# The place of the product with V in TensorE's order, and of the maxima's copy in ScalarE's

## The diff under test

TensorE's order in a unit was: burst, first chunk, score pair, turned maxima, second chunk. It becomes: first chunk, score pair, burst, second chunk, turned maxima. The table of the bursts' units moves two of three bursts one unit later, and with them what is placed by them (the copy of the sums and its turn). The ring of banks is dealt out in the new order. ScalarE copies the turned maxima behind the two exponentials of the unit, no longer ahead of them. No instruction is added or taken away.

```diff
-        BURST_IN_8 = (4, 7, 9)
+        BURST_IN_8 = (5, 7, 10)
...
                 out += chunks[:1]
+                out += chunks[1:]
                 out += [("maxima", p - back, hl) for hl, back in due(at_m, k) if live(p, back)]
-                out += chunks[1:]
...
# ScalarE, in each unit
-                    for hl, back in due(at_m, k):
-                        if not live(p, back):
-                            continue
-                        h = GH * (p - back) + hl
-                        act.wait_ge(s_mtp, h + 1)
-                        wait_pos(act, s_ex, h)
-                        nc.scalar.copy(mT[MROW:MROW + MR, :],
-                                       bk(turn_bank(hl, p - back))[MROW:MROW + MR, 0:P]).then_inc(s_mtc, 1)
                     for c, back in due(at_chunk, k):
...
                         nc.scalar.activation(et_sb[b % NET][:, hl, :], bank, ACT.Exp).then_inc(s_expB, 1)
+                    for hl, back in due(at_m, k):
+                        if not live(p, back):
+                            continue
+                        h = GH * (p - back) + hl
+                        act.wait_ge(s_mtp, h + 1)
+                        wait_pos(act, s_ex, h)
+                        nc.scalar.copy(mT[MROW:MROW + MR, :],
+                                       bk(turn_bank(hl, p - back))[MROW:MROW + MR, 0:P]).then_inc(s_mtc, 1)
...
# TensorE, in each unit
-                    pieces(p, u, k)
                     todo = due(at_chunk, k)
                     chunk(p, u, *todo[0])
...
                         ins.then_inc(s_S, 1)
+                    pieces(p, u, k)
+                    for c, back in todo[1:]:
+                        chunk(p, u, c, back)
                     for hl, back in due(at_m, k):
...
                                          start=True, stop=True).then_inc(s_mtp, 1)
-                    for c, back in todo[1:]:
-                        chunk(p, u, c, back)
```

## The program it belongs to

```python
x = content                                  # (4, 1024, 256) f32
x = x + layernorm(attention(layernorm(x)))   # 16 heads of 16
x = x + layernorm(mixture(layernorm(x)))     # 8 experts, 2 per token
# attention, for each of 4 * 16 = 64 heads:
scores = Q @ K.T / sqrt(16)                  # 1024 x 1024
alpha = softmax(scores, axis=-1)             # over all keys
alpha = where(tril, alpha, 0)                # masked after the softmax
Y = alpha @ V
```

## Where the time went without the edit

| what | us |
|---|---|
| median of three runs | 1498.85 |
| lowest and highest run | 1496.71, 1498.89 |
| span of the profiled execution | 1495.5 |
| TensorE busy | 1389.6 |
| VectorE busy | 902.5 |
| ScalarE busy | 806.5 |
| GpSimd busy | 624.6 |

### Profiler output for the unedited kernel

One profiled execution on the slowest core, in us unless ns is written; L12 is line 12 of the kernel. 1 busy time (PEld: TensorE's weight loads), 2 busy tenths in 40 slices (PEclk: granted clock), 3 DMA queues, 4 the chain that ended last, 5 costly groups with the idle time before them and its releaser, 6 DMA issues.

```text
span 1495.5 us, 28704 instructions
## 1 busy us (share of the span) xinstructions
PE 1389.6 (93%) x9774; PEld 829.9 (55%) x9775; DVE 902.5 (60%) x1710; ACT 806.5 (54%) x1757; POOL 624.6 (42%) x749
## 2 busy tenths in 40 slices
PE   6888999999999999999999987999999999999990
PEld 3444333333333333333333334999999999999980
DVE  4587888888888898889988978741111111111115
ACT  4554777778788888888788885311111111111114
POOL 3234444544455544544455522333333333333325
PEclk9999999999999999999999998999999999999995
DMA  3665732112220223113232233666666666666647
GB/s 124 161 160 133 254 43 43 24 21 43 43 43 7 38 43 43 27 17 43 43 45 56 80 120 121 173 175 184 187 183 176 179 180 180 188 184 175 178 113 228
DMA packets 100406, 166.85 MB, mean 112 GB/s; under 512 B 12400, under 2 KB 67568, under 8 KB 100304
## 3 DMA queue, kind: packets, MB, share of 16 engines
q1 hardware_dynamic: 86672, 146.87, 36.8%
q0 software_dynamic: 13632, 18.69, 7.8%
HBM read 130.76 MB, written 34.77 MB: 111 GB/s over the span
## 4 chain that ended last, share of the span: by engine, by line
PE 73%; DVE 16%; issue 5%; POOL 2%; ACT 2%; DMA 2%; SPq 0%; POOLq 0%; DVEq 0%; ACTq 0%
PE ps L1277 17%; PE ps L1293 16%; PE ps L1177 12%; PE ps L1335 11%; DVE negmax L1793 9%; PE ps L1149 9%; PE ps L1142 2%; PE ps L1105 2%; DVE wfc L1767 1%; POOL wfc L878 1%; PE ps L1266 1%; POOL x L740 1%; DMA arena<-qk_parts 1%; ACT yx L893 1%; PE ps L1114 1%
## 5 line engine op out<-in xcount | busy, mean ns | idle before, releaser
L1793 DVE TENSOR_REDUCE negmax<-ps 128x1 f32<-128x1024 f32 x512 | 605.5, 1216 | 112.8 <-PE ps L1335 112.6
L986 ACT ACTIVATE wfc<-ps 128x512 f32<-128x512 f32 x768 | 430.3, 597 | 136.5 <-PE ps L1149 130.1
L1038 ACT ACTIVATE wfc<-ps 128x512 f32<-128x512 f32 x142 | 84.8, 597 | 423.5 <-PE ps L1277 423.5
L1277 PEld LDWEIGHTS ps<-yx,wfc 128*128 128x128 f32 x2272 | 265.8, 193 | 3.9 <-issue 0.6
L1277 PE MATMUL ps<-yx,wfc 128*128 128x128 f32 x2272 | 267.1, 276 | 0.0
L1293 PE MATMUL ps<-arena,wfc 128*128 x1136 | 257.2, 379 | 0.1
L800 POOL TENSOR_TENSOR wfc<-wfc,causal 128x512 f32<-128x512 f32 x128 | 162.4, 1269 | 227.2 <-issue 97.9
L866 POOL DMA_INDIRECT expert_out<-wfc,rt x71 | 112.8, 1589 | 299.9 <-DVE wfc L1729 289.3
L1293 PEld LDWEIGHTS ps<-arena,wfc 128*128 128x128 f32 x1136 | 210.4, 190 | 26.2 <-issue 0.6
L1335 PE MATMUL ps<-arena 96*128 96x512 bf16 x704 | 212.2, 383 | 12.6 <-DVE negmax L1793 9.1
L1149 PE MATMUL ps<-arena 120*128 120x512 bf16 x528 | 193.1, 386 | 2.7 <-ACT wfc L986 1.6
(11 more groups left out here) (212 smaller groups left out, 1270.7 us busy)
## 6 DMA issues: line engine op xcount, KB each, us to landing
wfc<-in_L_ffn_w_fc SPq DMA_DIRECT2D x71, 1024.0 KB, 5.3
arena<-qk_parts SPq DMA_DIRECT2D x132, 128.0 KB, 5.5
qk_parts<-x SPq DMA_DIRECT2D x32, 384.0 KB, 2.8
arena<-in_L_ffn_w_proj SPq DMA_DIRECT2D x8, 1024.0 KB, 8.3
wfc<-qk_parts SPq DMA_DIRECT2D x60, 128.0 KB, 5.1
expert_out<-rt SPq DMA_DIRECT2D x3, 1408.0 KB, 11.3
yx<-in_L_attn_content SPq DMA_DIRECT2D x8, 512.0 KB, 4.3
x<-in_L_attn_content SPq DMA_DIRECT2D x1, 4096.0 KB, 15.4
```

The costliest lines, as they stand in the source:

```text
L986: nc.scalar.activation(et_sb[b % NET][:, hl, :], bank, ACT.Exp).then_inc(s_expB, 1)
L1038: nc.scalar.activation(hidT[s][:, 4 * hf:4 * hf + 4, :], bk(1 + hf).rearrange("p (c t) -> p c t", c=4), ACT.Gelu).then_inc(s_ge, 1)
L1277: ins = nc.tensor.matmul(bk(1 + hf)[:, c * P:(c + 1) * P], w1[s][:, kc * FF + (4 * hf + c) * P:kc * FF + (4 * hf + c + 1) * P], xsT[:, kc, :],
L1793: nc.vector.tensor_reduce(negmax[:, hl % 2, i:i + 1], ps[:, 2 * (k % 2):2 * (k % 2) + 2, :], AX.XY, ALU.max, negate=True).then_inc(s_max, 1)
```

## On the chip

The kernel needs nearly the same time, 0.14% more.

| | median us | ratio to before, 95% interval |
|---|---|---|
| before | 1497.72 | |
| after | 1500.03 | 1.0014 (1.0008 to 1.0021) |

The change costs 0.14%: 2.3 us where a gain of some 18 us was forecast. Both medians are of 20 runs. The profiled execution of after has a span of 1496.9 us, with 1389.4 us of TensorE busy, 902.6 of VectorE, 786.0 of ScalarE and 624.9 of GpSimd.

A forecast was written before the change was run, and what follows sets the result against it. VectorE's row maxima were taken to set the attention stage's pace, with TensorE arriving late. Some 19 us of VectorE's 112.6 us of waits given back, less about 1 us for the later last burst, made 1481 us, range 1456 to 1500 us.

The forecast's parts named there:

- the same work stands between two score pairs as before: TensorE's order: two transposed scores and one burst stand between two score pairs, before and after; only TensorE's waiting place moves.
- the second transposed score waits ahead of the burst for ScalarE, and this wait will run under the burst: TensorE, second transposed score: its waits for a free bank, 16.1 and 13.7 us in 200 us, run under the burst.
- the sixth of VectorE's 112.6 us given back: VectorE's waits for score pairs, 112.6 us: a sixth, some 19 us, was taken as given back.
- the maxima's turn behind the second score: TensorE: the turn waits 7.1 us in 200 us for GpSimd and would no longer hold up the second transposed score.
- The way to the other side: ScalarE's three banks run dry, its 31.2 us of waits grow by half: about 1510 us; slower by over 0.2%, chance 0.18.
- the table: Bursts a unit later: the 3.3 us wait for the sums' copy gets one unit more; the last burst costs about 1 us.

## Looking back

### Why the prediction was wrong

**The main cause.** The new order ends TensorE's waits for VectorE at the score pairs and puts about as much waiting for ScalarE in their place, so the kernel took 1500.03 us where it had taken 1497.72. From 200 to 800 us, first of before, then of after (us in total, times, longest):

```profile
PEld ps L1335 <- DVE negmax L1793: 41.8, 97, 0.9
...
PE ps L1335 <- DVE negmax L1793: 9.9, 31, 0.5
```

```profile
PE ps L1149 <- ACT wfc L978: 10.4, 58, 0.2
...
PEld ps L1334 <- DVE negmax L1793: 1.8, 9, 0.2
PE ps L1149 <- ACT ps L973: 1.7, 8, 0.2
```

By the matmuls, whose ends are modelled, the pairs' 9.9 us for VectorE are gone, and the transposed scores wait 10.4 + 1.7 us for ScalarE where they had no such row. The weight loads' 41.8 us overlap the 9.9 us and are not added to them. Such idle times tell who waits for whom, and not the time: in the kernel with the maxima moved alone, 5.5 us faster, the pairs' matmuls have 16.0 us of them.

The new waits come about as follows: with the burst straight behind the score pair, ScalarE gets no transposed score for 0.43 + 1.21 = 1.64 us by the chain's pieces (pair and burst), where it had been 1.21 us (the burst alone). Its waits for TensorE in these 600 us went from 98.8 + 2.9 us in 174 waits to 96.5 + 39.9 us in 150 waits, on average from 0.58 to 0.91 us. It then has a row of exponentials to catch up on, and TensorE, which has three banks for them, waits there.

That it is ScalarE's time that takes the gain back is shown by two kernels in which, from the second group on, each exponential covers half its columns: 1491.51 us in the old order, 1469.26 us in the new. The new order is 22.3 us ahead there, and 2.3 us behind with full exponentials.

**Right: the same work stands between two score pairs as before.** The order in the program shows it. What the prediction did not say is that the pairs themselves waited for VectorE and would stop doing so.

**Wrong: the second transposed score waits ahead of the burst for ScalarE, and this wait will run under the burst.** This is the step that failed. The 16.1 and 13.7 us in 200 us were idle times of the weight load of that score, and nearly all of them lay under matmuls that were still running. The matmuls of that line, first of before, then of after, with their idle time last:

```profile
L1149 PE MATMUL ps<-arena 120*128 120x512 bf16 x528 | 193.1, 386 | 2.7 <-ACT wfc L986 1.6
...
L1149 PE MATMUL ps<-wfc 120*128 120x512 bf16 x240 | 88.0, 383 | 0.7 <-ACT wfc L986 0.3
```

```profile
L1149 PE MATMUL ps<-arena 120*128 120x512 bf16 x528 | 187.2, 384 | 12.8 <-ACT wfc L978 8.1
...
L1149 PE MATMUL ps<-wfc 120*128 120x512 bf16 x240 | 85.4, 383 | 7.5 <-ACT wfc L978 4.4
```

Before, they were idle for 2.7 + 0.7 us in the whole kernel, and the chain of waits from 240 to 800 us has no step of ScalarE. There was hardly a wait for ScalarE to hide. After the change there is one: 12.8 + 7.5 us (rough, as the ends are modelled), and ScalarE is on the chain for 12.4%.

**Wrong: the sixth of VectorE's 112.6 us given back.** VectorE waits 113.2 us after; nothing came back. The sixth was a choice with no row behind it. With the exponentials halved VectorE's wait is 108.7 us in the old order and 85.4 us in the new, and the new order is 22.3 us faster. So the whole change holds a gain of about the size that was forecast (19 us), but not while ScalarE needs its full time. VectorE's wait alone does not measure it either: with the long exponential moved ahead of the pair it was 92.0 us, and the kernel took 1497.20 us.

**Right in direction, and small: the maxima's turn behind the second score.** With the maxima moved alone the kernel took 1492.44 us, 5.5 us under before. Not foreseen was how much this part matters beside the burst: with the burst moved alone the kernel took 1529.75 us. The parts don't add up: -5.5 us and +32 us alone, +2 us together. The early place of the maxima's turn and copy costs 5.5 us with the burst in its old place and 29.7 us with the burst behind the pair (1529.75 - 1500.03), an estimated 0.1 and 0.5 us for each of 64 heads. How much of this is the turn on TensorE and how much the copy on ScalarE is not shown.

**The way to the other side was named and given too little chance.** The prediction said that pair and burst together would dry out ScalarE's banks, that its waits would grow by half, and gave 1510 us for it. They grew from 31.2 to 44.4 us in 200 us, by 42%. This mechanism is what happened, but at 2.3 us of loss and not some 11, as the waits for VectorE went away at the same time. Slower by over 0.2% had been given 18 in 100, and the band within 0.2%, in which the result lies, 14.

**A term of the wrong size: the table.** With all of the change but the bursts in their old units the kernel took 1496.82 us, 0.9988 (0.9978 to 0.9997) of before. The prediction booked the later table with some relief at the copy of the sums and 1 us of loss at the end. The wait for the copy did vanish, and the table still cost about 3 us, which is as much as the whole loss. So ScalarE's waits explain the gain that failed to come, and the table why the result lies just above before and not just below.

One sentence of the Trainium skill bears on this. Its page Perfetto Trace Analysis (Optimization Strategy) says that a gap which repeats on the engine that should be saturated can mean too little room in SBUF or PSUM for the next tile. The trace agrees in part: TensorE's gap comes back at the transposed score that waits for one of three banks (12.8 + 7.5 us of idle matmuls in the new order), and with the exponentials halved, which frees the banks sooner, it is 0.6 + 1.4 us. No run changed the number of banks.

### What to carry to other kernels

TensorE here feeds two engines through a few banks each, and whenever it does something long, one of them gets a gap; moving the long piece behind one feed spared VectorE and lengthened ScalarE's gap by that feed's length (0.43 us on 1.21 us). Before such a move, ask two things. Is there a wait to be hidden? The chain of waits and the idle time of the matmuls said no, 3.4 us in the whole kernel; the idle time of the weight loads said yes, and lay under running matmuls. And how much slack has the engine whose gap grows? Here ScalarE was busy for 451.9 of 560 us from 240 to 800 us, and though it was not on the chain before, it came onto it. And test the parts of a change one by one: here one part alone gains 5.5 us, and it is also what keeps the other part from losing 32.

### What the hardware showed that was not expected

ScalarE's busy time fell from 806.5 to 786.0 us though the count of its instructions stayed at 1757. An exponential of 128x512 that comes alone takes 0.60 us, and three that come one behind the other take 1.56 us, 0.52 us each, since their spans overlap. After the change instructions follow one another like this more often: from 240 to 800 us, 764 of ScalarE's 1007 start before the one ahead has ended, where it was 608 of 1014, and the overlap grew from 61.1 to 75.1 us, most of what the busy time fell by. So less busy time was no sign of less work here.

TensorE's busy time told nothing either: it was 1394.4 us in the kernel of 1529.75 us and 1376.6 us in that of 1469.26 us. The page Perfetto Trace Analysis of the Trainium skill (Identifying the Most-Contended Engine) says that busy time of matmuls is no good measure of how near to its limit a kernel is, and these two runs agree: both have the same 9774 matmuls, and the 17.8 us between their busy times don't follow the 60.5 us between their times.
